# Router on raw rows, delay weights by threshold, and smaller moves of work in a two-layer gated transformer on one core

### What is the reference?

```python
# block 2: the router
x = _layernorm(x1)
logits = x @ wg
gates = softmax(logits)
idx = argmax(gates)                       # row -> expert; position in it by a cumulative sum
h = gelu(dispatched @ w1 + b1)
expert_out = h @ w2 + b2                  # then scattered back, times the gate
# block 3: autocorrelation
Q, K, V = q @ Wq + bq, k @ Wk + bk, v @ Wv + bv
corr_mean = irfft(rfft(Q) * conj(rfft(K))).mean(-1)
w, idx = top_k(corr_mean, 5)              # int(log(257)) = 5
w = softmax(w)
out = sum over k of w[k] * roll(V, -idx[k]), then @ Wo + bo
# block 4: scale = sigmoid(clip) * max(abs(x)) / 127 over the whole tensor, twice
```

### What was edited?

- The router takes the raw rows of `x1`: its weights are centred once over the model dimension, and the row's scale goes into the exponent. It runs one round earlier, its positions too, so the rounds without attention are gone; the last batch's router stands behind the loop, between pieces of the keys and values of block 3. A third unit of those comes ahead of the experts.
- The experts' last product goes by halves of 128 rows, each in a bank and with a semaphore of its own, and each half is scaled and scattered by itself.
- The query bias meets the keys' mean by small matmuls (columns) and one 128-partition multiply, in place of two instructions on a single partition.
- The last round's sums of spectral products go by halves, and the correlation's matmuls wait for each half.
- The delay weights come from a comparison of the whole tile with the fifth largest value, ties by position, times one exponential of the tile.
- The output bias is added on GpSimd for three batches and on VectorE for five, there behind the delay chain.
- The maximum over partitions is one matmul against the identity with a broadcast operand, and one reduction.
- ScalarE and VectorE share the normalisation of the first round of block 3 and of the last ahead of block 4.

```diff
+                gp.wait_ge(gx.sem, gx.at(r))
+                gp.wait_ge(ap2.sem, ap2.at(r))
...
-                if r.shift(-3).valid:
-                    scatter(r.shift(-3))
+                if r.shift(-2).valid:
+                    scatter(r.shift(-2))
+                if r.shift(-1).valid:
+                    q = r.shift(-1)
+                    if q.shift(-2).valid:
+                        gp.wait_ge(gx.sem, gx.at(q.shift(-2)))
+                    scales_of(q, ln2, rs2, ap2, mv2, vare2, rstdg[:, q.parity], nmean2, nmr2)
                 if r.shift(1).valid:
                     normalise(r.shift(1), 0)
                 if r.n == 0:
                     values(r.shift(1))
-                if r.shift(-1).valid:
-                    scales_of(r.shift(-1), ln2, rs2, ap2, mv2, vare2, rstd2, nmean2, nmr2)
                 if r.shift(1).valid:
                     normalise(r.shift(1), 1)
...
                 gp.wait_ge(idk, r.n + 1)
-                gp.wait_ge(ye.sem, ye.at(r))
                 for t in range(CAP // P):
+                    gp.wait_ge(ye.sem, ye.at(r, t + 1))
                     gp.indirect_dma_start(out=xres, out_offset=bass.IndirectOffsetOnAxis(ap=eids[:, bass.ds(r.n * 2 + t, 1)], axis=0),
                                           in_=yex[:, r.parity, t, :], in_offset=None, bounds_check=B * TQ - 1,
                                           oob_is_err=False, compute_op=ALU.add).then_inc(stored[r.parity], 16)
...
-            rounds(gp, add_bias, B, 0, B - 1, 0, B // 2)
-            gp.wait_ge(x2b.sem, B)
-            gp.memset(hT[TAIL:P, IK - 1, :], 0.0).then_inc(tailed, 1)
-            gp.wait_ge(tailed, 1)
+            for n in range(BIAS):
+                add_bias(Round(0, n, B))
...
-            def kv_time(n):
+            def kv_time(n, part=None):
                 j, u, bank, _ = kv_unit(n)
-                if n % (B // 2) in (0, 1):
-                    pass
-                else:
-                    pe.wait_ge(eKV[j], n - j * B // 2 - 1)
-                for b in range(2):
+                if n in (2, 7):
+                    pe.wait_ge(eKV[j], 1 if n == 2 else 2)
+                for b in range(2) if part is None else (part,):
                     for k in range(DK):
                         t = (2 * u + b) * TC
                         ins = mm(ps[0:TC, bank, b * D:(b + 1) * D], ctxT[:, k, t:t + TC], w1a[:, 1 + j, k], k, DK)
-                ins.then_inc(pKV, 1)
+                if part != 0:
+                    ins.then_inc(pKV, 1)
 
...
+            def centre():
+
+                pe.wait_ge(eV, B)
+                for k in range(DK):
+                    ins = mm(ps[:, 7, 0:E], onesf[:], wg[:, k], k, DK)
+                ins.then_inc(pCN, 1)
+
...
-                pe.wait_ge(ap2.sem, ap2.at(r))
...
                 if r.shift(-1).valid:
                     pe.wait_ge(sl.sem, sl.at(r.shift(-1), 1))
+                else:
+                    pe.wait_ge(cen, 1)
                 for t in range(2):
                     for k in range(DK):
                         o = (t * DK + k) * P
-                        ins = pe.transpose(ps[:, 7, o:o + P], xn2[:, r.parity, t, k * P:(k + 1) * P], ident[:])
+                        ins = pe.transpose(ps[:, 7, o:o + P], x[:, r.n * 2 + t, k * P:(k + 1) * P], ident[:])
                 ins.then_inc(pX2.sem, 1)
 
...
                 lo = ps[:, 7, 0:2 * E].rearrange("p (t e) -> p t e", t=2)
                 m = mask[:, 2 * r.n:2 * r.n + 2]
                 pe.matmul(lo, trib[:], m, start=True, stop=False)
...
                 if n2.valid:
                     turn_in(n2)
-                if pp.valid:
-                    turn_router(pp)
                 if n.valid:
                     scores(n, 1)
-                if b.valid:
-                    turn(b, 1, 0)
-                    turn(b, 1, 1)
-                if r.n == B:
-                    pe.wait_ge(ld["w1a"], 16)
-                    pe.wait_ge(ld["dft"], 16)
-                    pe.wait_ge(ms.sem, ms.at(p))
-                    kv_time(0)
-                    kv_time(1)
-                if pp.valid:
-                    router(pp)
-                if b.valid:
-                    turn(b, 1, 2)
+                if p.valid:
+                    turn_router(p)
+                turn(b, 1, 0)
...
-            for n in range(B + 3):
+            for n in range(B):
                 body(Round(0, n, B))
-            pe.wait_ge(x1s.sem, x1s.at(Round(0, B - 1, B)))
+            final = Round(0, B - 1, B)
+            positions(final.shift(-1))
+            project(final)
+            pe.wait_ge(ld["w1a"], 16)
+            pe.wait_ge(ld["dft"], 16)
+            pe.wait_ge(ms.sem, ms.at(final))
+            kv_time(0, 0)
+            turn_router(final)
+            kv_time(0, 1)
+            router(final)
+            kv_time(1, 0)
+            positions(final)
+            kv_time(1, 1)
             kv_freq(0)
             kv_freq(1)
-
+            kv_time(2)
+            kv_freq(2)
...
-                pe.wait_ge(ldw2[r.parity], 16 * (r.half + 1))
+                pe.wait_ge(ldw2[r.parity], 32 * (r.half + 1))
                 pe.wait_ge(gl.sem, gl.at(r))
-                if r.shift(-2).valid:
-                    pe.wait_ge(ye.sem, ye.at(r.shift(-2)))
                 for t in range(2):
+                    if r.shift(-1).valid:
+                        pe.wait_ge(ye.sem, ye.at(r.shift(-1), t + 1))
                     for f in range(FK):
-                        ins = mm(ps[:, 6 + r.parity, t * D:(t + 1) * D], hid[:, r.parity, f, t * P:(t + 1) * P], w2[:, r.parity, f], f, FK)
-                ins.then_inc(pG2.sem, 1)
+                        ins = mm(ps[:, 6 + t, 0:D], hid[:, r.parity, f, t * P:(t + 1) * P], w2[:, r.parity, f], f, FK)
+                    ins.then_inc(pG2.sem, 1)
...
 
-            kv_freq(2)
+            kv_freq(3)
             pe.wait_ge(ewp, 7)
-            kv_freq(3)
-
...
+
+
+            pe.wait_ge(eKF, 2 * (B // 2))
+            for b in range(B):
+                for m in range(DK):
+                    ins = pe.matmul(ps[:, 3, b * DK + m:b * DK + m + 1], kvf[0:1, 0, b // 2, 0, b % 2, m * P:(m + 1) * P], onesf[0:1, 0:1],
+                                    start=True, stop=True)
...
+
+            pe.wait_ge(dcs, 4)
+            for m in range(DK):
+                pe.matmul(ps[:, 3, 0:TQ], bqk[:, m].rearrange("p b h -> p (b h)"), onesf[:, 0:1].broadcast_to([P, TQ]), start=(m == 0), stop=False)
             pe.wait_ge(ld["corrm"], 16)
             for j in range(4):
-                pe.matmul(ps[:, 3, 0:TQ], pc[:, j].rearrange("p b h -> p (b h)"), corrm[:, j], start=(j == 0), stop=False)
-            pe.wait_ge(dcs, 2)
-            ins = pe.matmul(ps[:, 3, 0:TQ], dcq[:].rearrange("p b h -> p (b h)"), corrm[0:1, 0], start=False, stop=True)
+                if j % 2 == 0:
+                    pe.wait_ge(sp.sem, B + j // 2)
+                ins = pe.matmul(ps[:, 3, 0:TQ], pc[:, j].rearrange("p b h -> p (b h)"), corrm[:, j], start=False, stop=(j == 3))
             ins.then_inc(pCO.sem, 1)
-            kv_freq(4)
...
-            kv_time(6)
-            kv_time(7)
+            kv_freq(6)
             pe.wait_ge(tk.sem, tk.per)
             for k in range(DK):
-                ins = pe.transpose(ps[:, 3, TQ + k * P:TQ + (k + 1) * P], wts[:, 0, k * P:(k + 1) * P], ident[:])
+                ins = pe.transpose(ps[:, 3, TQ + k * P:TQ + (k + 1) * P], wts[:, k * P:(k + 1) * P], ident[:])
...
+            kv_time(7, 0)
             pe.wait_ge(eWT.sem, 1)
...
+            kv_time(7, 1)
...
                 pe.wait_ge(ready, value)
-                pe.transpose(ps[0:1, 2, 0:P], am1[:], ident[:]).then_inc(pMX, 1)
-                pe.wait_ge(ready, value + 1)
-                pe.matmul(ps[:, 2, P:P + 1], onesf[0:1, :], am2[0:1, :], start=True, stop=True).then_inc(pMX, 1)
+                pe.matmul(ps[:, 2, 0:P], am1[:].broadcast_to([P, P]), ident[:], start=True, stop=True).then_inc(pMX, 1)
             largest_of_all(sc, 1)
...
-                act.mul(ntop[:], top[:, :, 0], -1.0).then_inc(gx.sem, 1)
-                act.wait_ge(gx.sem, gx.at(r, 1))
-                act.wait_ge(ga.sem, ga.at(r, 4))
+                act.wait_ge(ga.sem, ga.at(r))
                 for t in range(2):
-                    act.activation(gexp[:, t], ps[:, 7, t * E:(t + 1) * E], ACT.Exp, bias=ntop[:, t:t + 1],
+                    act.activation(gexp[:, t], lgs[:, t], ACT.Exp, bias=ntop[:, t:t + 1], scale=rstdg[:, r.parity, t:t + 1],
                                    accum_out=xn2[:, r.parity, t, D + 1:ROW]).then_inc(gx.sem, 1)
 
...
                     probs(n, 1)
-                if pp.valid:
-                    gate(pp)
+                if p.valid:
+                    norm2(p)
+                    gate(p)
                 if b.valid:
                     copy_attended(b)
-                if p.valid:
-                    norm2(p)
             first, second = Round(0, 0, B), Round(0, 1, B)
```

(137 more changed lines are left out.)

125 lines of the change are left out of this document (64 added, 61 removed).

### What does the profiler show before the change?

How to read it: one execution, slowest core, us unless ns; L and a number is a source line. 1 busy time by engine, 2 the same in 40 slices (tenths; PEclk the granted TensorE clock), 3 DMA queues, 4 the chain that set the end, 5 groups by cost and what they waited for, 6 DMA issues and landing times.

```text
span 450.9 us, 6540 instructions
## 1 busy us (share of the span) xinstructions
PE 400.6 (89%) x2174; PEld 307.3 (68%) x2174; DVE 262.2 (58%) x526; ACT 207.7 (46%) x390; POOL 227.2 (50%) x357
## 2 busy tenths in 40 slices
PE   8999999999887699999999999699969995787475
PEld 7667778887775288888888886388637884232242
DVE  1677898999932265622012111567695885389795
ACT  3464686767662242211222112466223355786562
POOL 5359577888864410321122214367865663364053
PEclk9999999999999579999999999899997998699588
DMA  7339961101111227745784314600000000000023
GB/s 232 110 87 365 365 252 36 35 26 48 48 48 48 78 44 272 216 178 166 221 243 124 100 25 44 188 1 0 1 0 0 1 1 2 0 1 0 1 79 107
DMA packets 22574, 42.77 MB, mean 95 GB/s; under 512 B 2592, under 2 KB 17832, under 8 KB 20368
## 3 DMA queue, kind: packets, MB, share of 16 engines
q1 hardware_dynamic: 19120, 37.08, 24.7%
q0 software_dynamic: 3424, 5.31, 5.3%
HBM read 31.57 MB, written 11.16 MB: 95 GB/s over the span
## 4 chain that ended last, share of the span: by engine, by line
PE 62%; DVE 12%; POOL 9%; issue 9%; ACT 5%; DMA 3%; POOLq 0%; DVEq 0%; ACTq 0%; SPq 0%
PE ps L738 47%; PE ps L808 5%; PE ps L834 4%; POOL rstd L536 2%; POOL wbuf L673 2%; PE ps L928 1%; DVE wbuf L1725 1%; DVE wbuf L1864 1%; DVE hmaxs L1820 1%; POOL nmean L531 1%; POOL wbuf L693 1%; PE ps L970 1%; PE ps L771 1%; DVE wbuf L1862 1%; DVE pc L1686 1%
## 5 line engine op out<-in xcount | busy, mean ns | idle before, releaser
L648 POOL DMA_INDIRECT residual_rows<-pool,eids x16 | 24.9, 1554 | 76.2 <-DVE pool L1668 73.7
L1338 ACT ACTIVATE pool<-ps,b 128x256 f32<-128x256 f32 x64 | 26.7, 470 | 70.5 <-PE ps L738 70.5
L738 PE MATMUL ps<-dspT,wbuf 128*128 128x256 f32 x256 | 58.0, 386 | 0.0
L738 PE MATMUL ps<-wbuf,pool 128*128 128x256 f32 x256 | 56.4, 379 | 0.0
L738 PEld LDWEIGHTS ps<-dspT,wbuf 128*128 128x128 f32 x256 | 49.1, 194 | 7.0 <-issue 0.3
L738 PEld LDWEIGHTS ps<-wbuf,pool 128*128 128x128 f32 x256 | 48.6, 190 | 6.6
L1668 DVE SCALAR_TENSOR_TENSOR pool<-ps,dg,b2g 128x256 f32<-128x256 f32 x16 | 7.0, 479 | 77.9 <-issue 65.2
L560 POOL TENSOR_TENSOR pool<-pool,rden 128x1232 f32<-128x1232 f32 x16 | 36.1, 2254 | 10.7 <-DVE rden L1520 10.6
L1238 ACT ACTIVATE xn<-x,nmr,rstd 128x256 f32<-128x256 f32 (+1 forms) x48 | 26.2, 593 | 23.5 <-POOL nmr L538 21.8
L1220 ACT COPY pool<-ps 104x512 f32<-104x512 f32 x48 | 26.4, 584 | 19.3 <-PE ps L834 19.3
L738 PE MATMUL ps<-w1b,wbuf 128*128 128x256 f32 x128 | 30.1, 379 | 0.0
(11 more groups left out here) (227 smaller groups left out, 842.2 us busy)
## 6 DMA issues: line engine op xcount, KB each, us to landing
wbuf<-in_w SPq DMA_DIRECT2D x16, 1024.0 KB, 5.1
dispatched<-pool SPq DMA_DIRECT2D x4, 516.0 KB, 6.0
dsp<-dispatched SPq DMA_DIRECT2D x8, 258.0 KB, 6.5
residual_rows<-x SPq DMA_DIRECT2D x8, 256.0 KB, 2.4
x<-residual_rows SPq DMA_DIRECT2D x8, 256.0 KB, 4.5
out<-x SPq DMA_DIRECT2D x8, 256.0 KB, 2.2
x<-in_x SPq DMA_DIRECT2D x1, 1280.0 KB, 9.3
w0b<-in_w SPq DMA_DIRECT2D x4, 256.0 KB, 7.3
```

Source lines behind the costliest of these rows:

```text
L648: gp.indirect_dma_start(out=xres, out_offset=bass.IndirectOffsetOnAxis(ap=eids[:, bass.ds(r.n * 2 + t, 1)], axis=0), in_=yex[:, r.parity, ...
L738: return pe.matmul(o, l, r, start=(k == 0), stop=(k == n - 1))
L1338: act.activation(hid[:, r.parity, f], ps[:, 2 + f // 2, (f % 2) * CAP:(f % 2 + 1) * CAP], ACT.Gelu_apprx_tanh, bias=b1[:, bass.ds(r.n * FK ...
```

### How fast was the old version?

| what | before |
|---|---|
| median of three runs | 454.65 us |
| the profiled execution's own time | 452.63 us |
| its span, first to last instruction | 450.9 us |
| TensorE busy | 400.6 us (89%) |
| VectorE busy | 262.2 us (58%) |
| ScalarE busy | 207.7 us (46%) |
| GpSimd busy | 227.2 us (50%) |
| mean granted TensorE clock | 0.938 |
| 20 to 120 us (attention loop): TensorE busy, clock | 97.10 of 100 us, 1.00 |
| 140 to 150 us: TensorE busy, clock | 4.13 of 10 us, 0.77 |
| 150 to 165 us: TensorE busy, clock | 14.42 of 15 us, 0.59 |
| 165 to 280 us (experts): TensorE busy, clock | 114.59 of 115 us, 1.00 |
| 330 to 340 us: TensorE busy, clock | 6.22 of 10 us, 0.83 |
| indirect DMA issue of the expert rows on GpSimd, mean of 16 | 1554 ns |

### Faster or slower?

New time over old: 0.9701, so faster.

The changed kernel takes 441.06 us (median of four runs, 440.84 to 442.09), the kernel before 454.48 us beside it. The ratio is 0.9701, 95% interval 0.9652 to 0.9751: faster by 3%.

The account below looks back on a forecast made before the run. Gain expected from three stretches where TensorE waits for chains of other engines: 6 (router), 3 (experts' end), 7.5 (correlation to transposition), plus 2 (maxima, normalisations), sum 18.5, less 1 for filler: 437 us, range 431 to 445.

Parts of the forecast that it names:

- the router: Between the last batch's output projection and the first expert rows: one router pass goes, 5.3 us; net 6 us with clock and loop.
- the end of the experts: Behind the experts: one row scatter left, not two, 1.54 plus 0.3 us; single-partition product gone, about 1.2; net 3 us.
- the filler: Filler work that now competes for TensorE: 1 us taken off the summed gain.
- The chain from the correlation: Correlation to transposition: eleven steps of 0.15 to 0.45 us remain, about 4 us where 10.4 stood; stretch net 7.5.
- the loop: Attention loop: one more router inside it gives back some 1.5 us of the router pass's gain.
- The clock's 2 us: Ahead of and into the experts: clock, 0.59 from 150 to 165 us, recovers sooner with keys and values in the gap.
- The halved last sum: Ahead of the delay chain: half the correlation's matmuls go ahead of the last sum, 1.5 us.
- The maxima and the shared normalisations: The two global maxima and the shared normalisations together give 2 us.
- The way in which the kernel would be slower: Raw rows tie router to same-round residual; VectorE, GpSimd stall, 3 us in each of seven rounds: 458 us; slower 0.04.

### Why was the prediction right in its sum and wrong in some terms?

Forecast were 437 us, with a range of 431 to 445; measured 441.06. **The main cause of the gain is the stretch between the correlation and the delay weights: VectorE no longer works on them beside GpSimd, and needs fewer steps.** From VectorE's copy of the correlation to TensorE's transposition of the weights it takes 4.3 us, before 10.4. With the five masks and all of GpSimd's bias additions put back, and every other part of the change kept, the kernel took 449.60 us, 8.5 of the 13.4 us. Giving five of GpSimd's eight bias additions to VectorE, and nothing else, brought the kernel before to 448.72 us beside 452.62 (ratio 0.9852, 0.9761 to 0.9943). The forecast gain was 17.5 us, the measured one 13.4: the router, the end of the experts and the filler were each over-forecast by 2 to 4 us, and that the range held owes something to 1.8 us behind the chain that were not forecast at all.

- *The chain from the correlation would shrink from 10.4 to 4 us.* It did: 10.4 to 4.3. The reason given, eleven short steps for five masks and four sums, is the lesser half. With the masks back and GpSimd quiet a mask took 0.34 us and not 1.02, the chain 5.9 us and the kernel 444.32; with the new steps and GpSimd's eight additions beside them the chain took 7.5 us and the kernel 451.81. The step at fault is taking the new steps at their undisturbed length without asking why the old ones were long. The 4 us came true because another part of the change, the shared bias, took GpSimd out of the way; that is luck. The Trainium skill's page "SBUF — State Buffer", section "Who interferes with whom", says that VectorE and GpSimd share a pair of ports as a lock held for a whole instruction, which VectorE's scalar operations ask for in a two-port mode, and its operations with two SBUF inputs against a GpSimd instruction that reads SBUF. The trace agrees: masks of 1.31 us beside additions of 1.29, one of 1.97 beside a memset of 1.83, and 0.40 with GpSimd idle; the steps with two tensors took 1.37 us beside additions and 0.48 without.
- *Nothing was forecast for the clock behind the chain.* In the kernel before, TensorE waits 3.3 us for the weights and the eight matmuls with them take 3.78 us, at a clock of 0.57 (336 to 340 us; mostly the lower of its two levels, 1.2 GHz); after the change it waits 0.9 us and they take 1.95, at 1.00 (328 to 332 us). That is 1.8 us beyond the chain.
- *Filler that competes for TensorE would cost 1 us.* Mis-sized: from the weights' spectra to the first residual of block 3 it takes 12.5 us, before 9.4, so 3.1 us of the gain were lost. There the last unit's spectrum (the filler) stands behind the first inverse transform; put ahead of it, into a wait of 2.8 us, it let the stretch take 9.4 us again. Part of the loss is the clock, 0.68 from 336 to 340 us with the filler behind the wait: in the run with the five masks put back the same order ran at 1.00 and took 10.8 us, so by estimate the order costs 1.4 and the clock 1.7.
- *The router's move would give 6 us net: 5.3 for a pass, 2 for the clock, less 1.5 in the loop.* The failed term is the loop: it grew by 4.2 us over seven rounds, with the move alone as in the whole change, while the way from the last product of weights and values to the experts shrank by 5.9 with the move alone and by 5.7 in the whole change. By round it grew by 0.7, 1.4 and 0.6 us, then by 0.1 three times, and by 1.1 in the last: the cost lies at the loop's ends and not in each round. One more router pass and one more set of positions lie inside the loop. Behind the last product ScalarE normalises the rows of the batch before and runs the router's exponentials ahead of the copy that the projection waits for, so from the end of the product (138.85) to the projection (140.65) it takes 1.8 us, where it took 0.7. The move alone gave 2.6 us (451.24 beside 453.81). The clock's 2 us came as 1.8: the experts took 114.7 us from first rows to last product, not 116.5. All of it lies in the first expert's round (8.5 us, before 10.3), with the clock at 1.00 from 150 to 165 us where it was 0.59; from the second expert's rows on it took 106.2 us in both kernels, so the halved last product, the other change there, gave nothing to it. It is put down to the third unit of keys and values ahead of the experts, since with the router's move alone, without that unit, they took 116.7; the unit alone was not tried.
- *The single scatter and the bias by columns would give 3 us.* The scatter gave 2.4: the read of the residual starts 5.1 us behind the last expert, not 7.5. The query bias took it back, since its small matmuls hold TensorE for 3.73 us and the first transform starts at 287.26 with its rows ready at 285.28. The rows themselves came later behind the read than before (8.2 us, not 7.2). At the third transform 0.8 us are left.
- *The halved last sum would give 1.5 us.* From the third transform to the copied correlation 0.8 came. (The forecast's own 1.5 and 6.4 for the chain make 7.9 us, where it has 7.5.)
- *The maxima and the shared normalisations would give 2 us.* From the first residual to the end it takes 97.4 us, not 99.4, but the reason holds for about half. The two maxima took 1.71 and 1.64 us, not 2.41 and 1.85, and the way to the first is 0.2 us shorter: 1.1 in all, of which 0.6 went lost between the two. The other 1.4 us came behind the second maximum (28.5 us, not 29.9), where the granted clock was 0.80 and not 0.73. With the masks put back, and the same work there, this stretch took 29.9 us at 0.73, so that part comes from neither the maxima nor the normalisations, and the forecast had no reason for it.

So the terms are, by rows, 0.5 for the router (1.5, less the 1.0 by which this execution reached the loop's first product later, at 38.47; with the same code there other runs reached it from 37.50 on), 1.8 for the clock of the experts, 0.8 and 0.8 up to the correlation, 6.1 for the chain and 1.8 for the clock behind it, 3.1 lost to the filler, 1.9 at the end: 10.6 us of span. The medians say 13.4, as the profiled execution of the kernel before was one of its quicker ones (452.63 us, the median 454.48) and that of the kernel after its slowest (442.09, the median 441.06). The way in which the kernel would be slower, 3 us in each of seven rounds, was seen at a fifth of its size: 4.2 us in all. That the loop grew is shown; how its 4.2 us divide among the causes above is only read from the trace, and was not tried.

### What carries over to other kernels?

When an instruction of VectorE takes longer than its shape needs, look at what GpSimd runs in the same microseconds before shortening VectorE's work: moving the neighbour gave 3.9 us here without touching the chain. Work taken off a drained end and put into a loop that TensorE fills has to be priced by the loop's growth, not by its own busy time. Filler belongs into the wait itself: with two matmuls placed one step behind it, 3.1 of the 11.8 us won up to the weights' spectra were gone at the first residual. And a forecast for one part of a change has to say which other part it leans on: here the short chain stayed short only with GpSimd's additions moved.

### What did the runs show of the hardware?

- VectorE doesn't merely slow beside GpSimd, it waits whole instructions out, as the ends show: the same mask of 256 columns took 0.40, 1.31 or 1.97 us, by what GpSimd ran, and the longest ended at 334.67, just behind GpSimd's memset of 1.83 us (334.52). Copies from PSUM (0.42 us), the maximum (0.43) and the search for positions (0.42) kept their time beside eight additions.
- It goes the other way too, and one partition is enough: beside VectorE's product on one partition (2.26 us) a GpSimd subtraction of 128 x 2 took 2.15 us, and 0.20 in the next round.
- One wait of TensorE costs twice: with GpSimd's eight additions put back TensorE waited 4.1 us for the weights and not 0.9, and the same eight matmuls took 3.30 us as against 1.95; the clock over 30 us was 0.72 as against 0.94.
- A float32 matmul of one contracted row and one column isn't free: 16 of them (32 records) took 3.73 us at a granted clock of 1.00. TensorE had no gap behind them, yet the next 5.2 us, to 292.50, were granted 0.67, and the transform's 16 records took 5.41 us; 16 of the same shape took 3.62 later in the same execution (at 313.22).
